# The inverse deviation of the heads in the first attention: a power on GpSimd, or a root on ScalarE and a reciprocal on VectorE

## The chip, the cores and the metric

The kernel runs as one program on 1 core of one Trainium2 chip. The metric is the device time of one execution in microseconds (us); lower is better. In the profile PE is TensorE (PEld its weight loads), ACT is ScalarE, DVE is VectorE, POOL is GpSimd and SP is SyncE.

## The reference

Four layers run one after the other over 8 sequences of 256 tokens, 256 columns wide, with a residual addition and a normalisation after each: an attention with 16 heads of 16 columns, a feed-forward layer of 1024 hidden units, an attention with 32 heads, and a layer of experts. The change lies in the first attention alone:

```python
def layernorm(x, scale, bias, eps=1e-05):
    m = jnp.mean(x, axis=-1, keepdims=True)
    v = jnp.var(x, axis=-1, keepdims=True)
    return (x - m) * jax.lax.rsqrt(v + eps) * scale + bias

def polynomial_attention(q, k, v, degree, is_causal):     # degree 4
    a = jnp.einsum('bhnd,bhmd->bhnm', q, k) ** degree
    if is_causal:
        a = jnp.tril(a)
    denom = jnp.sum(a, axis=-1, keepdims=True)
    return jnp.einsum('bhnm,bhmd->bhnd', a / denom, v)

    q = apply_rope(q, cos, sin)
    k = apply_rope(k, cos, sin)
    ...
    q = layernorm(q, ln_scale, ln_bias)      # over the 16 columns of each head
    k = layernorm(k, ln_scale, ln_bias)
    out = polynomial_attention(q, k, v, DEGREE, True)
```

So each token has 16 heads of q and 16 of k, and each of them has an inverse deviation of its own, rsqrt(v + eps).

## The kernel before

**Tiling.** The first two layers run interleaved in one stretch, from the start to about 390 us. One iteration `i` (0 to 7) treats one sequence of 256 tokens, laid on 128 partitions as two tiles. The deviations of a sequence are then a tile of 128 partitions x 64 columns (2 tiles x q and k x 16 heads). It is held in `hvar` (sums of squares) and `hrs` (what is made of them), two pieces of the buffer `small`.

**Order.** The order on every engine is written out by hand: an iteration has 8 slots `p`, one for each pair of heads, and `slot(i, p)` on PE, ACT and DVE lists what that engine does in it. Each engine works its list strictly in this order, and waits at semaphores. Slot p of iteration i holds:

- the attention of sequence i: PE forms the scores of two heads (L710, L711), ACT squares them (`square`, L1285), POOL cuts the causal triangle (`masks`, L2228, two instructions a slot), and ACT or DVE squares again (`quartic`, L1268 on ACT and L1725 on DVE, in turns), then PE mixes the values (L728)
- the feed-forward layer of sequence i - 2, from iteration 2 on, one tile m of hidden units a slot: PE `gate_up` (12 matmuls, L437 to L439), ACT `silu` (L1297), DVE `product` (L1737), ACT `hidden_hi` (L1304), DVE `hidden_lo` (L1743), PE `down`
- the preparation of sequence i + 1. On DVE: rotation (slots 0, 1), mean and `centre` (slot 1, L1689), `variance` (slot 2, L1694, after ACT's squares L1241), `normalised` (end of slot 3, L1698 and L1699), `times_scale` (slot 4, L1703), `plus_bias` (slot 4, L1707), the parts for the transposes (slots 5 and 6, with ACT's `head_hi_parts`, L1255, in slot 5)

PE's `gate_up(m)` waits for `product(m - 1)`, since both use one bank of PSUM, and its `down` waits for `hidden_lo`.

**The deviation before.** `deviation(b)` is one square root on ACT (L1246), at the end of slot 3, and `normalised(b)` on DVE takes the reciprocal of it (L1698) before it multiplies (L1699). ACT's functions come from tables; the root and the silu aren't in one table, so a table load stands ahead of a root that follows a silu (L1246), and ahead of the silu that follows it (L1297). In slot 4 that silu stands behind the copies of the slot.

**GpSimd.** POOL's list is: constants; eight parts of the feed-forward weights, `raw_part(j)`, each split into a high and a low half (L2172 and L2177); two constants more; then the masks of all slots, with a few small things between: `x1_rstd` (L2219, L2221; after the masks of slot 3, from iteration 3 on) and `layernorm_rstd` (L2193, L2196; after those of slot 6), which form inverse deviations of whole rows as a sum and a power of exponent -0.5 on 128x2 tiles. The last layer does the same on 128x4 tiles (`layernorm3`: L2333, L2334, L2336, L2339), where L2336 is the power and L2339 a plain product.

**Start.** Sequence 0 is prepared ahead of iteration 0, with no attention beside it: `variance(0)`, `deviation(0)`, `normalised(0)` and so on, one after the other, until PE can turn the first heads.

Of the kernel before, what the change touches and what calls it, by code (L numbers as in the profile page):

```python
# [22 lines left out]
ALU = mybir.AluOpType  # L23
ACT = mybir.ActivationFunctionType
# [11 lines left out]
EPS = 1e-5  # L36
# [4 lines left out]
H0, D0 = 16, 16  # L41
# [50 lines left out]
def program(nc, x, rope, ln, aw0, wu1, aw2, rel, wu3, router, sel, out):  # L92
    with ExitStack() as ctx:
# [126 lines left out]
        minus_half = small[:, 56:120]  # L220
        hsum = small[:, 120:184]
        hvar = small[:, 184:248]
        hrs = small[:, 248:312]
        mneg = small[:, 312:320]
        eps_col = small[:, 320:321]
# [143 lines left out]

        PARTS = {1: TILES1, 2: TILES1 + len(AW2_ORDER)}  # L370
        LOADS = {1: 0, 2: len(AW2_ORDER)}
        IN_STEPS = 13
        OUT_STEPS = {0: 4, 2: 6}
        LOADS3 = LOADS[2] + 3 * iterations[2]
        PARTS3 = PARTS[2] + 3 * iterations[2]
# [232 lines left out]
        def _(pe):  # L608
# [15 lines left out]
            def qk(f, b, t):  # L624

                tok = slice(P * t, P * (t + 1))
                for k in range(KT):
                    m = product3(pe, ps[:, b_qk(f, b, t), :], XT_a[0][:, k, tok], XT_a[1][:, k, tok],
                                 AW[:, 0, k, 0:512], AW[:, 1, k, 0:512], k == 0, k == KT - 1)
                m.then_inc(qk_ready[f], 1)  # L630

            def v(f, b):

                for t in range(2):
                    tok = slice(P * t, P * (t + 1))
                    for k in range(KT):
                        m = product3(pe, ps[:, b_v(f, b), S * t:S * (t + 1)], XT_a[0][:, k, tok], XT_a[1][:, k, tok],
                                     AW[:, 0, k, 512:768], AW[:, 1, k, 512:768], k == 0, k == KT - 1)
                m.then_inc(v_ready[f], 1)
# [54 lines left out]
            def first_layer():  # L694
# [80 lines left out]
                def dense(i, p):  # L775

                    left = n - 1 - i
                    if p == 0:
                        if left:
                            pe.wait_ge(in_step, IN_STEPS * (i + 1) + 3)  # L780
                            qk(0, i + 1, 1)
# [7 lines left out]
                    if p == 2 and left:  # L789
                        pe.wait_ge(in_step, IN_STEPS * (i + 1) + 6)  # L790
                        v(0, i + 1)
# [402 lines left out]
        def _(act):  # L1194
# [37 lines left out]
            def first_layer():  # L1232
# [4 lines left out]
                n = iterations[0]  # L1237

                def centred_squares(b):
                    act.wait_ge(in_step, IN_STEPS * b + 8)  # L1240
                    act.square(SQ, CEN).then_inc(cen_squared, 1)  # L1241

                def deviation(b):

                    act.wait_ge(in_step, IN_STEPS * b + 9)
                    act.activation(hrs, hvar, ACT.Sqrt, scale=1.0 / D0, bias=eps_col).then_inc(head_std, 1)  # L1246

                def head_hi_parts(b):

                    act.wait_ge(in_step, IN_STEPS * b + 13)  # L1250
                    n5 = SQ.rearrange("p (t w h d) -> p t w h d", t=2, w=2, h=H0)
                    for w, (dst, places) in enumerate(((QS, (0, 2)), (KS, (0, 1)))):
                        d5 = dst.rearrange("p (t h s d) -> p t h s d", t=2, h=H0, s=4)
                        for s in places:
                            act.copy(d5[:, :, :, s, :], n5[:, :, w]).then_inc(split_hi[0], 1)  # L1255
# [6 lines left out]
                def quartic(i, p, first):  # L1262

                    act.wait_ge(masked, H0 // 2 * i + p + 1)
                    if p >= 4 or not first:

                        act.wait_ge(mixed0, H0 // 4 * i + p // 2 - 1)
                    act.square(P4(p), U(p)).then_inc(quartic_odd, 1)  # L1268
# [6 lines left out]
                def square(i, p):  # L1275

                    act.wait_ge(score_ready[0], H0 // 2 * i + p + 1)
                    if p >= 2 or i:

                        if p % 2:  # L1280
                            act.wait_ge(quartic_odd, H0 // 4 * i + p // 2)
                        else:
                            act.wait_ge(quartic_even, H0 // 4 * i + p // 2)
                    b = score_bank(i, p)
                    act.square(U(p), ps[:, b:b + 2, 0:384]).then_inc(squared, 1)  # L1285
# [6 lines left out]
                def silu(m):  # L1292

                    act.wait_ge(gate_ready[1], m + 1)
                    if m >= 2:
                        act.wait_ge(prod_ready[1], m - 1)
                    act.activation(sg[:, m % 2, :], ps[:, gate_bank(m), 0:S], ACT.Silu).then_inc(silu_ready[1], 1)  # L1297

                def hidden_hi(m):

                    act.wait_ge(prod_ready[1], m + 1)
                    if m >= 2:
                        act.wait_ge(down_done[1], m - 1)
                    act.copy(HT_1[:, m % 2, 0, :], hf[:, m % 2, :]).then_inc(hid_hi[1], 1)  # L1304
# [31 lines left out]
                def slot(i, p):  # L1336

                    m = H0 // 2 * (i - LAG1) + p - 1
                    square(i, p)
                    if p == 2 and i < n - 1:  # L1340
                        centred_squares(i + 1)
                    if m >= 1:
                        hidden_hi(m - 1)
                    if p % 2 == 0 and (p or i):
                        quartic(i, p - 1, not i)
                    if p not in (4, 5) and m >= 0:
                        silu(m)
                    dense(i, p)
                    if p in (4, 5) and m >= 0:
                        silu(m)  # L1350
                    if p == 3 and i < n - 1:
                        deviation(i + 1)

                x_hi(0, 0)
                act.wait_ge(aw0_raw_rest, 16)
                act.copy(AW[:, 0, :, 512:1024], aw0_in[:, :, 512:1024]).then_inc(aw0_hi, 1)
                stage_v(0, 0)
                centred_squares(0)
                x_hi(0, 1)
                deviation(0)  # L1360
                head_hi_parts(0)
                for q in range(2):
                    turned_heads(0, q)
# [183 lines left out]
        def _(dve):  # L1547
# [3 lines left out]
            def step(count, value, m, alone=False):  # L1551

                m.then_inc(count, 1)
                dve.wait_ge(count, value)
                if alone:
                    apart(dve)
# [87 lines left out]
            def first_layer():  # L1644
# [16 lines left out]
                n = iterations[0]  # L1661
                rh = ROT.rearrange("p (n d) -> p n d", d=D0)
                ch = CEN.rearrange("p (n d) -> p n d", d=D0)
                sh = SQ.rearrange("p (n d) -> p n d", d=D0)
                full = [P, 4 * H0, D0]
# [14 lines left out]
                def rotated(b):  # L1680

                    dve.wait_ge(in_step, IN_STEPS * b + 6)
                    step(rope_added, b + 1, dve.tensor_tensor(ROT, ROT, ROT2, ALU.add))
# [10 lines left out]
                    dve.tensor_reduce(hvar, sh, AX_X, ALU.add).then_inc(in_step, 1)  # L1694

                def normalised(b):
                    dve.wait_ge(head_std, b + 1)
                    step(in_step, IN_STEPS * b + 10, dve.reciprocal(hrs, hrs))  # L1698
                    step(in_step, IN_STEPS * b + 11, dve.tensor_tensor(ch, ch, hrs.unsqueeze(2).to_broadcast(full), ALU.mult))  # L1699

                def times_scale(b):
                    step(in_step, IN_STEPS * b + 12,
                         dve.tensor_tensor(ch, ch, lnt[:, 0:D0].unsqueeze(1).to_broadcast(full), ALU.mult))  # L1703

                def plus_bias(b):
                    step(in_step, IN_STEPS * b + 13,
                         dve.tensor_tensor(sh, ch, lnt[:, D0:2 * D0].unsqueeze(1).to_broadcast(full), ALU.add))  # L1707

                def lo_parts(b, w):
# [449 lines left out]
        def _(pool):  # L2159
# [45 lines left out]
            def raw_part(j):  # L2205

                pool.wait_ge(raw_loaded[j // 4], 64)
                split_hi_part(j, WU[:, j, 0, :], raw_tile[j % RAW1])
                split_lo_part(j, WU[:, j, 1, :], WU[:, j, 0, :], raw_tile[j % RAW1])
# [6 lines left out]
            def x1_rstd(b):  # L2216
# [3 lines left out]
                pool.wait_ge(rstd_step, b + 1)  # L2220
                pool.tensor_tensor(rstd1, rstd1, minus_half[:, 0:2], ALU.pow).then_inc(ffn_rstd, 1)  # L2221

            def masks(i, p):

                pool.wait_ge(squared, H0 // 2 * i + p + 1)
                for block in (0, 2):
                    u = U(p)[:, :, P * block:P * (block + 1)]
                    m = pool.affine_select(out=u, in_=u, compare_op=ALU.is_ge, fill=0.0, base=0,  # L2228
                                           pattern=[[0, 2], [1, P]], channel_multiplier=-1)
                m.then_inc(masked, 1)  # L2230

            aw = AW[:].rearrange("p a b c -> p a (b c)")
            n = iterations[0]
            for j in range(TILES1):
                raw_part(j)
            pool.wait_ge(bias_ready, 1)
            pool.wait_ge(aw0_ready, 2)
            pool.memset(filler[:, :, 0:E + 1], 0.0).then_inc(filler_ready, 1)
            pool.iota(filler[:, :, E + 1:ROW].bitcast(I32), [[P, FILLERS], [0, 1]], 2 * T, 1).then_inc(filler_ready, 1)
            for i in range(n):  # L2240
                for p in range(H0 // 2):
                    masks(i, p)
                    if p == 3 and i > LAG1:
                        x1_rstd(i - LAG1 - 1)
                    if p == 6 and i:
                        layernorm_rstd(0, i - 1, 2)
                    if p == 4 and i == n - 2:
                        pool.wait_ge(qk_ready[0], 2 * n)
                        aw2_part(0)
                    if p == 1 and i == n - 1:  # L2250
                        aw2_part(1)
# [169 lines left out]
```

## Time and profile before

| | |
|---|---|
| median of 3 runs | 1075.96 us (1069.68 to 1077.04) |
| the profiled execution | 1073.16 us, of which 1071.1 us is the span of the trace |
| busy: PE, PEld, DVE, ACT, POOL | 84%, 68%, 67%, 64%, 27% of the span |
| granted TensorE clock, mean | 0.952 of full speed |
| the interleaved first two layers | 0 to about 390 us |

A busy share is an average over the whole span. What a change is worth has to be read in the stretch where it works, by which wait ends last there. Times in the rows are us from the start of the span, unless ns is named.

### The profile page before, as it was taken

How to read it: one execution, taken by the hardware profiler on the slowest of the kernel's cores; microseconds unless marked ns; L12 is line 12 of the kernel's file. 1: busy time of each engine (PE TensorE's matmuls, PEld its weight loads, DVE VectorE, ACT ScalarE, POOL GpSimd, SP SyncE). 2: the span in 40 equal slices, each digit the busy share in tenths (PEclk: the TensorE clock that was granted, in tenths of full speed). 3: DMA queues.
4: the chain of work that ended last, by engine and by line, in shares of the span. 5: the costliest groups of instructions: out<-in, count | busy, mean ns of one | idle time of the engine just before them, and what ended most of it. 6: DMA issues, size and time to landing. Idle time of an engine off the chain costs nothing.

```text
span 1071.1 us, 21733 instructions
## 1 busy us (share of the span) xinstructions
PE 898.5 (84%) x7200; PEld 725.5 (68%) x7200; DVE 722.2 (67%) x2090; ACT 683.4 (64%) x1472; POOL 290.9 (27%) x377
## 2 busy tenths in 40 slices
PE   3466888988889898889898989898988899799993
PEld 2345777877778787566565656566655688688882
DVE  4768767767775556778788878787877553265446
ACT  2366757666576335888888888887987423266633
POOL 3834322223233210200202010111111217434445
PEclk9688999999999999999999999999999999899995
DMA  6020220210000010110202020201011302244452
GB/s 200 7 61 1 69 70 11 70 41 1 21 21 21 21 41 22 50 25 2 61 0 60 0 60 0 60 0 51 2 51 32 105 16 100 80 114 112 114 185 81
DMA packets 58545, 54.56 MB, mean 51 GB/s; under 512 B 17921, under 2 KB 54017, under 8 KB 58466
## 3 DMA queue, kind: packets, MB, share of 16 engines
q1 hardware_dynamic: 55058, 44.18, 14.2%
q0 software_dynamic: 3408, 9.34, 2.6%
q8 instruction: 47, 0.77, 0.3%
q14 instruction: 32, 0.26, 0.1%
HBM read 32.85 MB, written 20.65 MB: 50 GB/s over the span
## 4 chain that ended last, share of the span: by engine, by line
PE 50%; DVE 20%; ACT 13%; issue 11%; POOL 3%; DMA 1%; DVEq 0%; ACTq 0%; SPq 0%; POOLq 0%
PE ps L437 10%; PE ps L438 8%; PE ps L439 8%; ACT G L1401 6%; PE ps L937 5%; PE ps L655 4%; PE ps L954 3%; POOL xs L2317 3%; DVE G L1876 3%; PE ps L925 2%; PE ps L728 2%; ACT G L1411 2%; PE ps L670 1%; ACT RT L1226 1%; PE ps L1117 1%
## 5 line engine op out<-in xcount | busy, mean ns | idle before, releaser
L1401 ACT ACTIVATE G<-G,small 128x256 f32<-128x256 f32 x512 | 231.3, 507 | 54.4 <-DVE small L1876 53.0
L1876 DVE CUSTOM_DVE_ANT_0 G<-ps,nb 128x256 f32<-128x256 f32 x512 | 190.9, 419 | 74.6 <-PE ps L925 73.1
L937 PE MATMUL ps<-ident,G 128*128 128x128 f32 x1024 | 161.8, 288 | 39.6 <-ACT G L1401 36.9
L937 PEld LDWEIGHTS ps<-ident,G 128*128 128x128 f32 x1024 | 112.2, 143 | 75.9 <-issue 27.5
L437 PE MATMUL ps<-WU 128*128 128x256 f32 x384 | 120.4, 313 | 36.2 <-DVE wu_rows L1737 24.5
L2228 POOL TENSOR_SCALAR_AFFINE_SELECT G<-G 128x256 f32<-128x256 f32 x128 | 79.3, 643 | 181.2 <-ACT G L1285 181.2
L1411 ACT COPY G<-ps 128x512 f32<-128x512 f32 x192 | 111.2, 579 | 11.3 <-PE ps L937 11.0
L438 PE MATMUL ps<-WU 128*128 128x256 f32 x384 | 111.4, 290 | 0.0
L439 PE MATMUL ps<-WU 128*128 128x256 f32 x384 | 111.2, 290 | 0.0
L437 PEld LDWEIGHTS ps<-WU 128*128 128x128 f32 x384 | 75.8, 197 | 44.2 <-issue 28.5
L2193 POOL TENSOR_SCALAR small<-small 128x2 f32<-128x2 f32 x16 | 7.1, 443 | 351.7 <-DVE small L1573 351.7
L655 PE MATMUL ps<-ident,RT 128*128 128x128 f32 x512 | 71.9, 287 | 18.9 <-DVE RT L1716 18.1
L655 PEld LDWEIGHTS ps<-ident,RT 128*128 128x128 f32 x512 | 59.5, 146 | 27.1 <-DVE RT L1716 13.4
L438 PEld LDWEIGHTS ps<-WU 128*128 128x128 f32 x384 | 76.2, 199 | 0.2
L439 PEld LDWEIGHTS ps<-WU 128*128 128x128 f32 x384 | 76.1, 198 | 0.0
L1285 ACT ACTIVATE G<-ps 128x768 f32<-128x768 f32 x64 | 52.0, 813 | 33.9 <-PE ps L711 33.6
L954 PE MATMUL ps<-G 128*32 128x256 f32 x1024 | 70.3, 393 | 0.8 <-ACT G L1411 0.8
L925 PE MATMUL ps<-RT 32*128 32x256 f32 x512 | 64.6, 329 | 5.5 <-DVE small L1876 2.9
L925 PEld LDWEIGHTS ps<-RT 32*128 32x128 f32 x512 | 38.1, 184 | 39.6 <-issue 25.1
L1297 ACT ACTIVATE wu_rows<-ps 128x256 f32<-128x256 f32 x64 | 24.4, 382 | 58.9 <-PE ps L439 58.9
L1737 DVE TENSOR_TENSOR wu_rows<-ps,wu_rows 128x256 f32<-128x256 f32 x64 | 26.8, 418 | 49.0 <-ACT wu_rows L1297 39.1
L1204 ACT CAST RT<-ps 128x512 fp32r<-128x512 f32 x64 | 36.9, 577 | 29.7 <-PE ps L655 29.7
(239 smaller groups left out, 2257.1 us busy)
## 6 DMA issues: line engine op xcount, KB each, us to landing
xs<-G SPq DMA_DIRECT2D x8, 645.0 KB, 6.5
G<-xs SPq DMA_DIRECT2D x39, 128.0 KB
G<-in_x SPq DMA_DIRECT2D x16, 256.0 KB, 2.8
G<-x SPq DMA_DIRECT2D x16, 256.0 KB, 3.1
wu_rows<-yy SPq DMA_DIRECT2D x8, 512.0 KB, 8.5
x<-G SPq DMA_DIRECT2D x15, 256.0 KB, 3.0
wu_rows<-in_wu SPq DMA_DIRECT2D x8, 384.0 KB, 4.8
wraw<-in_wu SPq DMA_DIRECT2D x8, 256.0 KB, 2.9
```

What stands on the lines that cost most here:

```text
L437: pe.matmul(o, lh, rh, start=start, stop=False, skip_group_check=True)
L438: pe.matmul(o, lh, rl, start=False, stop=False, skip_group_check=True)
L439: return pe.matmul(o, ll, rh, start=False, stop=stop, skip_group_check=True)
L655: m = pe.transpose(ps[:, bank, S * g + P * t:S * g + P * (t + 1)], w[:, t, 2 * n + g, :], ident[:])
L925: m = pe.matmul(ps[:, SCORE_BANKS[n % 3], S * t:S * (t + 1)], QT[r, g, P * t:P * (t + 1)], KTT[r, g, :], start=True, stop=True, tile_posit ...
L937: m = pe.transpose(ps[:, 2 + h % 2, S * kt + P * t:S * kt + P * (t + 1)], prob(h)[:, t, P * kt:P * (kt + 1)], ident[:])
L954: m = pe.matmul(ps[32 * j:32 * j + 32, MIX_BANK, S * (quad % 2):S * (quad % 2 + 1)], vp[:, kt, at:at + 32], probT(h)[:, kt, :], start=kt = ...
L1285: act.square(U(p), ps[:, b:b + 2, 0:384]).then_inc(squared, 1)
L1401: m = act.activation(prob(h)[:, t, :], prob(h)[:, t, :], ACT.Exp, scale=-1.0, bias=mneg[:, k:k + 1])
L1411: act.copy(probT(h), halves(2 + h % 2)).then_inc(probT_act, 1)
L1876: m = dve.tensor_tensor_reduce(prob(h)[:, t, :], ps[:, SCORE_BANKS[h % 3], S * t:S * (t + 1)], nbv[:, t, :], 1.0, -FMIN, ALU.add, ALU.min, ...
L2228: m = pool.affine_select(out=u, in_=u, compare_op=ALU.is_ge, fill=0.0, base=0, pattern=[[0, 2], [1, P]], channel_multiplier=-1)
```

## The change

The root on ACT goes away, and with it the reciprocal on DVE. POOL gets a new function `deviation(b)`: a TENSOR_SCALAR that forms v/16 + eps (128x64), and a TENSOR_TENSOR with the power of exponent -0.5 (128x64). DVE's `normalised(b)` waits for the second of them. `deviation(0)` stands between the third and the fourth of POOL's eight weight parts, `deviation(i + 1)` behind the masks of slot 3 of iteration i, ahead of `x1_rstd`. The number of steps that `in_step` counts falls from 13 to 12 for each sequence.

```diff
-                def deviation(b):
-
-                    act.wait_ge(in_step, IN_STEPS * b + 9)
-                    act.activation(hrs, hvar, ACT.Sqrt, scale=1.0 / D0, bias=eps_col).then_inc(head_std, 1)
-
...
-                    if p == 3 and i < n - 1:
-                        deviation(i + 1)
-
...
-                deviation(0)
                 head_hi_parts(0)
...
                 def normalised(b):
-                    dve.wait_ge(head_std, b + 1)
-                    step(in_step, IN_STEPS * b + 10, dve.reciprocal(hrs, hrs))
-                    step(in_step, IN_STEPS * b + 11, dve.tensor_tensor(ch, ch, hrs.unsqueeze(2).to_broadcast(full), ALU.mult))
+                    dve.wait_ge(head_std, 2 * b + 2)
+                    step(in_step, IN_STEPS * b + 10, dve.tensor_tensor(ch, ch, hrs.unsqueeze(2).to_broadcast(full), ALU.mult))
...
+            def deviation(b):
+
+                pool.wait_ge(in_step, IN_STEPS * b + 9)
+                pool.tensor_scalar(hrs, hvar, 1.0 / D0, EPS, ALU.mult, ALU.add).then_inc(head_std, 1)
+                pool.wait_ge(head_std, 2 * b + 1)
+                pool.tensor_tensor(hrs, hrs, minus_half, ALU.pow).then_inc(head_std, 1)
+
...
             for j in range(TILES1):
                 raw_part(j)
+                if j == 2:
+                    deviation(0)
...
                     masks(i, p)
+                    if p == 3 and i < n - 1:
+                        deviation(i + 1)
                     if p == 3 and i > LAG1:
                         x1_rstd(i - LAG1 - 1)
```

POOL's list in iteration 3, before, from `layernorm_rstd` in slot 6 of iteration 2 to the masks of slots 4 to 6 (AFFINE_SELECT; the ten ahead are those of slot 7 and of slots 0 to 3, L2219 and L2221 are `x1_rstd`):

```order
L2193 TENSOR_SCALAR small<-small 128x2
L2196 TENSOR_TENSOR small<-small 128x2
L2228 AFFINE_SELECT G<-G 128x2x128 x10
L2219 TENSOR_SCALAR small<-small 128x2
L2221 TENSOR_TENSOR small<-small 128x2
L2228 AFFINE_SELECT G<-G 128x2x128 x6
```

The same place now (L2216 and L2218 are the new `deviation`, L2209 and L2211 are `x1_rstd`):

```order
L2183 TENSOR_SCALAR small<-small 128x2
L2186 TENSOR_TENSOR small<-small 128x2
L2225 AFFINE_SELECT G<-G 128x2x128 x10
L2216 TENSOR_SCALAR small<-small 128x64
L2218 TENSOR_TENSOR small<-small 128x64
L2209 TENSOR_SCALAR small<-small 128x2
L2211 TENSOR_TENSOR small<-small 128x2
L2225 AFFINE_SELECT G<-G 128x2x128 x6
```

Two instructions on 128x64 now stand ahead of `x1_rstd` and of the masks of slot 4.

ACT's list in iteration 2, before, from the silu of slot 3 to the square of slot 5 (L1285 squares scores, L1304 is `hidden_hi`, L1268 the quartic, L1204, L1260 and L1200 copy heads and x):

```order
L1297 ACTIVATE wu_rows<-ps 128x256
L1209 COPY G<-ps 128x512
L1246 ACT_TABLE_LOAD
L1246 ACTIVATE small<-small 128x64
L1285 ACTIVATE G<-ps 128x768
L1304 CAST WU<-wu_rows 128x256
L1268 ACTIVATE ring<-G 128x768
L1204 CAST RT<-ps 128x512
L1260 CAST RT<-ps 128x512
L1200 CAST RT<-ps 128x512
L1297 ACT_TABLE_LOAD
L1297 ACTIVATE wu_rows<-ps 128x256
```

The same place now (L1280, L1299, L1263, L1204, L1255 and L1200 are those copies and squares, L1292 is the silu):

```order
L1292 ACTIVATE wu_rows<-ps 128x256
L1209 COPY G<-ps 128x512
L1280 ACTIVATE G<-ps 128x768
L1299 CAST WU<-wu_rows 128x256
L1263 ACTIVATE ring<-G 128x768
L1204 CAST RT<-ps 128x512
L1255 CAST RT<-ps 128x512
L1200 CAST RT<-ps 128x512
L1292 ACTIVATE wu_rows<-ps 128x256
```

The root and both table loads are gone from the iteration; one load is left in all of the list ahead of the first silu. PE's list is the same in both kernels.

## Rows read from the trace of the kernel before

**Rows 1.** Page: the span, and the busy time of each engine.

```profile
span 1071.1 us, 21733 instructions
PE 898.5 (84%) x7200; PEld 725.5 (68%) x7200; DVE 722.2 (67%) x2090; ACT 683.4 (64%) x1472; POOL 290.9 (27%) x377
```

**Rows 2.** Timeline of DVE, iteration 4: start us, us, instruction [idle before].

```profile
209.70 1.21 DVE L1694 TENSOR_REDUCE small<-G 128x64 f32<-128x1024 f32 x1
...
214.27 0.55 DVE L1698 RECIPROCAL small<-small 128x64 f32<-128x64 f32 x1
214.85 1.23 DVE L1699 TENSOR_TENSOR G<-G,small 128x1024 f32<-128x1024 f32 x1
...
216.54 1.42 DVE L1703 TENSOR_TENSOR G<-G,lnt 128x1024 f32<-128x1024 f32 x1
219.94 0.42 DVE L1737 TENSOR_TENSOR wu_rows<-ps,wu_rows 128x256 f32<-128x256 f32 x1 [1.99 <-issue]
```

**Rows 3.** Timeline of ACT, slot 4 of iteration 4.

```profile
218.18 1.28 ACT L1297 ACT_TABLE_LOAD   x1
```

**Rows 4.** Groups by line, ACT: busy us, mean ns | idle before.

```profile
L1246 ACT ACT_TABLE_LOAD x6 | 7.7, 1283 | 0.1
L1297 ACT ACT_TABLE_LOAD x6 | 7.7, 1283 | 0.1
```

**Rows 5.** Timeline of PE, slot 5 of iteration 4.

```profile
220.52 0.35 PE L437 MATMUL ps<-WU 128*128 128x256 f32 x1 [2.00 <-DVE wu_rows L1737]
```

**Rows 6.** Windows, PE: stretch, us, busy (instructions), granted clock, DMA share, GB/s.

```profile
227.00:231.00 4.00, 3.86 (x20) 0.57 0.00 0
231.00:237.00 6.00, 6.00 (x61) 1.00 0.02 4
```

**Rows 7.** Timeline of POOL, slots 3 and 4 of iteration 4.

```profile
210.68 1.48 POOL L2228 TENSOR_SCALAR_AFFINE_SELECT G<-G 128x256 f32<-128x256 f32 x2 [4.16 <-ACT G L1285]
212.14 0.38 POOL L2219 TENSOR_SCALAR small<-small 128x2 f32<-128x2 f32 x1
212.60 0.71 POOL L2221 TENSOR_TENSOR small<-small 128x2 f32<-128x2 f32 x1
215.43 1.45 POOL L2228 TENSOR_SCALAR_AFFINE_SELECT G<-G 128x256 f32<-128x256 f32 x2 [2.12 <-ACT G L1285]
```

**Rows 8.** Groups by line and shape, POOL.

```profile
L2177 POOL TENSOR_TENSOR WU<-wu_rows,WU 128x768 fp32r<-128x768 f32 x8 | 16.0, 1998 | 0.6
L2196 POOL TENSOR_TENSOR small<-small 128x2 f32<-128x2 f32 x16 | 11.5, 722 | 1.3
...
L2336 POOL TENSOR_TENSOR small<-small 128x4 f32<-128x4 f32 x4 | 4.1, 1037 | 0.0
...
L2339 POOL TENSOR_TENSOR small<-small 128x4 f32<-128x4 f32 x4 | 0.8, 200 | 0.6
```

**Rows 9.** Timeline of the start: POOL's third weight part, DVE's multiplication, first masks.

```profile
26.59 1.81 POOL L2177 TENSOR_TENSOR WU<-wu_rows,WU 128x768 fp32r<-128x768 f32 x1
...
29.93 2.22 DVE L1699 TENSOR_TENSOR G<-G,small 128x1024 f32<-128x1024 f32 x1
...
49.80 0.78 POOL L2228 TENSOR_SCALAR_AFFINE_SELECT G<-G 128x256 f32<-128x256 f32 x2 [2.49 <-ACT G L1285]
```

**Rows 10.** Timeline of iterations 0 and 1: masks of slot 3, and `normalised`.

```profile
59.99 0.79 POOL L2228 TENSOR_SCALAR_AFFINE_SELECT G<-G 128x256 f32<-128x256 f32 x2 [4.64 <-ACT G L1285]
...
61.27 1.23 DVE L1699 TENSOR_TENSOR G<-G,small 128x1024 f32<-128x1024 f32 x1
...
88.48 0.76 POOL L2228 TENSOR_SCALAR_AFFINE_SELECT G<-G 128x256 f32<-128x256 f32 x2 [5.12 <-ACT G L1285]
...
92.41 1.23 DVE L1699 TENSOR_TENSOR G<-G,small 128x1024 f32<-128x1024 f32 x1
```

**Rows 11.** Timeline of iteration 6: masks of slot 3, `product` of slot 4.

```profile
300.02 1.48 POOL L2228 TENSOR_SCALAR_AFFINE_SELECT G<-G 128x256 f32<-128x256 f32 x2 [4.17 <-ACT G L1285]
...
308.80 0.42 DVE L1737 TENSOR_TENSOR wu_rows<-ps,wu_rows 128x256 f32<-128x256 f32 x1 [1.51 <-issue]
```

More of the change, by code:

```diff
@@ L371, in program @@
         LOADS = {1: 0, 2: len(AW2_ORDER)}
-        IN_STEPS = 13
+        IN_STEPS = 12
         OUT_STEPS = {0: 4, 2: 6}
@@ L1241, in centred_squares @@
                     act.square(SQ, CEN).then_inc(cen_squared, 1)
-                def deviation(b):
-                    act.wait_ge(in_step, IN_STEPS * b + 9)
-                    act.activation(hrs, hvar, ACT.Sqrt, scale=1.0 / D0, bias=eps_col).then_inc(head_std, 1)
                 def head_hi_parts(b):
-                    act.wait_ge(in_step, IN_STEPS * b + 13)
+                    act.wait_ge(in_step, IN_STEPS * b + 12)
                     n5 = SQ.rearrange("p (t w h d) -> p t w h d", t=2, w=2, h=H0)
@@ L1696, in normalised @@
                 def normalised(b):
-                    dve.wait_ge(head_std, b + 1)
-                    step(in_step, IN_STEPS * b + 10, dve.reciprocal(hrs, hrs))
-                    step(in_step, IN_STEPS * b + 11, dve.tensor_tensor(ch, ch, hrs.unsqueeze(2).to_broadcast(full), ALU.mult))
+                    dve.wait_ge(head_std, 2 * b + 2)
+                    step(in_step, IN_STEPS * b + 10, dve.tensor_tensor(ch, ch, hrs.unsqueeze(2).to_broadcast(full), ALU.mult))
                 def times_scale(b):
-                    step(in_step, IN_STEPS * b + 12,
+                    step(in_step, IN_STEPS * b + 11,
                          dve.tensor_tensor(ch, ch, lnt[:, 0:D0].unsqueeze(1).to_broadcast(full), ALU.mult))
                 def plus_bias(b):
-                    step(in_step, IN_STEPS * b + 13,
+                    step(in_step, IN_STEPS * b + 12,
                          dve.tensor_tensor(sh, ch, lnt[:, D0:2 * D0].unsqueeze(1).to_broadcast(full), ALU.add))
```

## The prediction

> **What bounds the kernel now.** I read the page first: over the whole span PE is busy 84%, DVE 67%, ACT 64% and POOL 27% [rows 1]. PE's matmuls set the pace on the whole and POOL looks free, but a share over the span says nothing of one wait, so I went to the stretch where the deviations are made and read the engines' timelines slot by slot.
>
> In iteration 4, `variance` ends at 209.70 + 1.21 = 210.91. DVE then has other work of slots 2 and 3, and takes up the reciprocal at 214.27 without having waited; the multiplication follows at 214.85 [rows 2]. So the root isn't waited for there. What is waited for comes a slot later. On ACT the silu of slot 4 stands behind a table load of 1.28 us [rows 3], DVE's `product` sits idle 1.99 us for that silu and starts at 219.94 [rows 2], and PE sits idle 2.00 us for `product` until 220.52 [rows 5]. That is one exposed wait in each of iterations 2 to 6, and 1.28 us of it are the table load. In iterations 0 and 1, without a feed-forward layer, and at the start, DVE's row of operations on 128x1024 sets the end: `normalised` starts at 61.27 and 92.41 [rows 10] and at 29.93 [rows 9].
>
> **What goes.** Before there are twelve table loads of 1283 ns, six ahead of the root and six ahead of the silu [rows 4]; eleven go. Those ahead of the root lie under PE's work of slot 3 and give nothing. Of those ahead of the silu the first stays; the other five are the exposed ones, 5 x 1.28 = 6.4 us at most. The reciprocal (0.55 us, eight times) goes from DVE [rows 2].
>
> **What comes: the price of the power.** The trace has no power on 128x64, so I bound it. A power on 128x2 takes 722 ns, one on 128x4 takes 1037 ns [rows 8]: 315 ns more for two columns, about 158 ns a column, on a fixed part of 722 - 315 = 407 ns. A plain product on 128x4 takes 200 ns [rows 8], so it is the power itself that costs by the column. On 64 columns: 407 + 64 x 158 = 10.5 us, my value. From below, a price that doesn't grow at all: 1.04 us, the 128x4 row. From above, all of the 128x2 row but a plain instruction's 200 ns charged to its two columns: 261 ns a column, 64 x 0.261 + 0.2 = 16.9 us. I take 10.5 because it is the slope between two measured sizes of the same instruction, and 64 lies beyond both in the same direction.
>
> The GPSIMD Engine Reference of the Trainium skill (Elementwise, side by side) counts some 2.6 cycles of 1.2 GHz for an element of a two-input operation, whatever it computes; by it 64 columns are about 0.14 us over a short instruction, an estimate from that page, and the sum would be that of the first rival below. The plain subtraction on 128x768 takes 1998 ns [rows 8], 2.6 ns a column, near what that rule says; the power's 158 ns a column is far from it.
>
> The TENSOR_SCALAR ahead of the power has no row on 128x64 either. I give it the 0.46 us from the start of `x1_rstd`'s sum to the start of its power (212.14 to 212.60) [rows 7]; its length on 128x2 was 0.38, so it may be some tenths off.
>
> **Where it lies.** Together 0.46 + 10.5 = 11.0 us, and POOL starts them when the masks of slot 3 end. Call X the power.
>
> - Start: the third weight part ends at 26.59 + 1.81 = 28.40, so the power ends at 39.4, and `normalised(0)` moves from 29.93 to 39.4 [rows 9]: 9.4 us, all on the path. Five weight parts behind it on POOL move by 11.0; the first masks had waited 2.49 us for ACT [rows 9], which covers the 1.6 us more.
> - Iteration 0: masks end at 60.78, the power at 71.7, against 61.27: 10.5 us. Iteration 1: 89.24, 100.2, against 92.41: 7.8 us [rows 10]. DVE's row behind it is the path there, so nothing takes it up.
> - Iteration 4: masks end at 212.16, the power at 223.1. Behind `normalised` on DVE stand `hidden_lo` (PE's `down` waits for it), `times_scale` and `product`: from the start of `normalised` to the end of `times_scale` 216.54 + 1.42 - 214.85 = 3.11 us, then `product` 0.42 [rows 2]. So `product` ends 0.46 + 10.5 + 0.04 + 3.11 + 0.42 = 14.5 us after the masks. Before it ended at 220.36, 8.2 us after them [rows 2, 7]. Shift: 6.3 us, the table load's 1.28 already in it, since the silu is then long done. Iterations 2, 3 and 5 are taken like it: 4 x 6.3 = 25.2. Iteration 6: masks end 301.48, `product` 309.22 [rows 11], 7.7 us; shift 6.8.
> - POOL itself: `x1_rstd` (212.14 to 213.31) and the masks of slot 4 (1.45 us) now follow the power [rows 7]: 223.1 + 1.2 + 1.45 = 225.8, before `product` ends at 226.7, and the quartic that wants them is behind that on DVE. No second stall, but with a POOL queue 1 us longer there would be.
>
> Sum: 9.4 + 10.5 + 7.8 + 25.2 + 6.8 = 59.7 us, or 8X - 24.3. Then the clock. From 227 to 231 the granted clock is 0.57 of full speed, near the lower of its levels (1.2 GHz), with 20 matmuls in 4 us, after the two waits of slots 4 and 5; behind it 61 run in 6 us at 1.00 [rows 6]. Such a stretch costs about 4 x 0.43 = 1.7 us. Each stall now leaves PE without work for some 6 to 10 us; I add 1 us for each of seven, as most iterations already hold one such stretch: 7 us.
>
> The profiled execution took 1073.16 us; 1073.2 + 59.7 + 7 = 1140 us. It lies 2.8 us under the median of the runs shown (1075.96), within their scatter.
>
> **The rivals.**
>
> 1. The power hardly grows with the columns. X = 1.04: start 0, iteration 0 +1.0, iteration 1 -0.6 (the reciprocal), five times -1.28: -6.0 us, 1067 us. For it: 10 us for 64 columns is long beside every other row of POOL, and the plain row's 2.6 ns a column. Against it: 1037 against 722 ns. This is the side of no change or a small gain; it decides below X of about 3 us. By ScalarE: Activation LUTs (Table sets) of the Trainium skill a switch of sets is to cost about 2.7 us, a wait behind the load included; five of them would make this rival about 1060 us by an estimate from that page. In the row the silu's load takes 1.28 us and `product` follows it closely [rows 2, 3], so 1.28 is used.
> 2. The columns are cheaper on a long row, a loop that fills. X = 5.9, halfway: 47.2 - 24.3 + 4 = 27 us, 1100 us.
> 3. The upper bound, X = 16.9: 135.2 - 24.3 + 7 = 118 us, 1191 us.
> 4. The exposed wait only moves: with X of 3 to 5 us DVE's stall in slot 3 takes the place of the wait for the silu in slot 4, and the result is 1073 to 1090 us. It needs X near 4, for which no row speaks.
>
> **How the numbers follow.** The forecast (X from 9 to 13, about 1121 to 1160 us) 0.70; rival 1 0.10; rivals 2 and 4 together 0.10; rival 3 and all above 1160 0.10. The time is that of the forecast. The range leaves out rival 1 and the ends of 2 and 3: 1098 to 1180 us. A measurement of this kernel can tell about 1% from no change, some 11 us: faster needs rival 1 and more gain than its rows show, 0.03; same is rival 1 and the low end of rival 4, 0.09; slower 0.88.
>
> **What would show it.** In the profile after: the POOL row of the new TENSOR_TENSOR on 128x64, near 10.5 us, eight times; DVE's multiplication by `hrs` idle before each, for POOL, some 8 to 10 us; no table load but the first two of ACT's stretch; PE idle about 8 us in slot 4, then a stretch at the lower clock; the masks of slot 4 not waited for. It is wrong if the power's row is under 3 us, or if the stall is long and PE has work left under it, which would be a cover that I haven't seen.

## The result, and the profile after

| | before | after |
|---|---|---|
| median | 1076.08 us (1069.29 to 1081.05, 10 runs) | 1160.5 us (1158.49 to 1169.89, 10 runs) |
| ratio to before, 95% interval | | 1.0811 [1.0772, 1.085] |
| the profiled execution | 1073.16 us | 1164.06 us |
| span of the trace | 1071.1 us | 1162.3 us |
| granted TensorE clock, mean | 0.952 | 0.914 |

The kernel is 8.1% slower. The page after, where [rows 1] stood:

```profile
span 1162.3 us, 21722 instructions
PE 921.1 (79%) x7200; PEld 740.6 (64%) x7200; DVE 715.6 (62%) x2082; ACT 666.9 (57%) x1453; POOL 379.7 (33%) x393
```

PE does the same 7200 matmuls and is busy 22.6 us longer with them (4.8 of it in the second attention, 365.7 for 360.9), POOL 88.8 us longer with 16 instructions more. POOL is still the least busy engine of the five, at 33%.

POOL after, slots 3 and 4 of iteration 4, where [rows 7] stood, and the group of the power:

```profile
256.42 1.48 POOL L2225 TENSOR_SCALAR_AFFINE_SELECT G<-G 128x256 f32<-128x256 f32 x2 [4.16 <-ACT G L1280]
257.99 0.29 POOL L2216 TENSOR_SCALAR small<-small 128x64 f32<-128x64 f32 x1
258.36 10.55 POOL L2218 TENSOR_TENSOR small<-small 128x64 f32<-128x64 f32 x1
268.89 0.22 POOL L2209 TENSOR_SCALAR small<-small 128x2 f32<-128x2 f32 x1
269.19 1.56 POOL L2211 TENSOR_TENSOR small<-small 128x2 f32<-128x2 f32 x1
270.72 1.67 POOL L2225 TENSOR_SCALAR_AFFINE_SELECT G<-G 128x256 f32<-128x256 f32 x2
```

```profile
L2218 POOL TENSOR_TENSOR small<-small 128x64 f32<-128x64 f32 x8 | 84.4, 10556 | 0.7
```

The power takes 10.55 us. On DVE the multiplication by `hrs`, which had no wait in [rows 2], now waits for it, and `product` follows:

```profile
268.95 1.23 DVE L1689 TENSOR_TENSOR G<-G,small 128x1024 f32<-128x1024 f32 x1 [8.86 <-POOL small L2218]
270.21 0.43 DVE L1733 TENSOR_TENSOR WU<-wu_rows,WU 128x256 fp32r<-128x256 f32 x1
270.55 1.22 DVE L1693 TENSOR_TENSOR G<-G,lnt 128x1024 f32<-128x1024 f32 x1
271.80 0.42 DVE L1727 TENSOR_TENSOR wu_rows<-ps,wu_rows 128x256 f32<-128x256 f32 x1
```

Before, PE had two waits of some length in this iteration, the 2.00 us of [rows 5] and one of 2.17 us for the next `product`:

```profile
227.14 0.55 PE L437 MATMUL ps<-WU 128*128 128x256 f32 x1 [2.17 <-DVE wu_rows L1737]
```

Now it waits 7.52 us, not for `product` but one step earlier, for `hidden_lo`. That is the pattern over the feed-forward iterations, as the sums of PE's waits from 130 to 410 us show behind it (us in total, times, the longest):

```profile
270.69 0.58 PE L437 MATMUL ps<-WU 128*128 128x256 f32 x1 [7.52 <-DVE WU L1733]
```

```profile
PE ps L437 <- DVE WU L1733: 38.4, 5, 7.9
PE ps L437 <- DVE wu_rows L1727: 13.5, 10, 2.5
```

Where the 91.2 us of span came from, read off the starts of the multiplication by `hrs` on DVE and of the exponentials on ACT:

| stretch | longer by | predicted |
|---|---|---|
| start, to the first multiplication (29.93, now 39.62) | 9.7 | 9.4 |
| iteration 0 (61.27, now 80.62) | 9.7 | 10.5 |
| iteration 1 (92.41, now 120.11) | 8.3 | 7.8 |
| iterations 2 to 6 (to 304.18, now 378.14), and up to the second attention | 46.8 | 32.0, and 7 for the clock |
| second attention, first to last exponential (415.1, now 433.3) | 18.2 | 0 |
| the rest | -1.5 | 0 |

Iteration i multiplies for sequence i + 1, so the multiplication at 304.18 is that of iteration 6. Up to the second attention 74.5 us were added where 66.7 were forecast, and behind it, where the diff changes nothing, another 18.2.

### The profile page after: what moved, and what is told of

The parts are those of the page before. It is cut to its first block, busy times and chain, and to the rows that moved or that the text cites. A ratio compares the mean times of both kernels' runs of the same rounds, so it can differ in the third digit from the quotient of the medians.

```text
span 1162.3 us, 21722 instructions
## 1 busy us (share of the span) xinstructions
PE 921.1 (79%) x7200; PEld 740.6 (64%) x7200; DVE 715.6 (62%) x2082; ACT 666.9 (57%) x1453; POOL 379.7 (33%) x393
## 4 chain that ended last, share of the span: by engine, by line
PE 41%; DVE 18%; POOL 13%; ACT 13%; issue 11%; DMA 2%; DVEq 1%; SPq 0%; ACTq 0%; POOLq 0%
PE ps L437 8%; POOL small L2218 7%; PE ps L439 7%; PE ps L438 7%; ACT G L1392 6%; PE ps L655 4%; PE ps L937 4%; DVE G L1866 3%; PE ps L954 3%; POOL xs L2318 3%; PE ps L925 2%; ACT G L1402 2%; PE ps L728 1%; ACT RT L1226 1%; PE ps L1117 1%
## 5 line engine op out<-in xcount | busy, mean ns | idle before, releaser
L437 PE MATMUL ps<-WU 128*128 128x256 f32 x384 | 124.2, 323 | 65.3 <-DVE WU L1733 40.0
L437 PEld LDWEIGHTS ps<-WU 128*128 128x128 f32 x384 | 78.6, 205 | 73.6 <-DVE WU L1733 45.4
L439 PE MATMUL ps<-WU 128*128 128x256 f32 x384 | 114.3, 298 | 0.0
L438 PE MATMUL ps<-WU 128*128 128x256 f32 x384 | 114.2, 298 | 0.0
L655 PE MATMUL ps<-ident,RT 128*128 128x128 f32 x512 | 77.2, 300 | 36.5 <-DVE RT L1706 35.7
L1280 ACT ACTIVATE G<-ps 128x768 f32<-128x768 f32 x64 | 52.0, 812 | 88.0 <-PE ps L711 87.8
L655 PEld LDWEIGHTS ps<-ident,RT 128*128 128x128 f32 x512 | 64.8, 156 | 46.0 <-issue 23.3
L2218 POOL TENSOR_TENSOR small<-small 128x64 f32<-128x64 f32 x8 | 84.4, 10556 | 0.7
L438 PEld LDWEIGHTS ps<-WU 128*128 128x128 f32 x384 | 79.5, 207 | 0.2
L439 PEld LDWEIGHTS ps<-WU 128*128 128x128 f32 x384 | 79.2, 206 | 0.0
L954 PE MATMUL ps<-G 128*32 128x256 f32 x1024 | 73.3, 407 | 0.8 <-ACT G L1402 0.8
L2353 POOL DMA_INDIRECT yy<-G x39 | 37.2, 955 | 67.1 <-ACT G L1486 67.1
L1204 ACT CAST RT<-ps 128x512 fp32r<-128x512 f32 x64 | 36.9, 577 | 36.6 <-PE ps L655 36.6
```

The source lines that it names most:

```text
L437: pe.matmul(o, lh, rh, start=start, stop=False, skip_group_check=True)
L438: pe.matmul(o, lh, rl, start=False, stop=False, skip_group_check=True)
L439: return pe.matmul(o, ll, rh, start=False, stop=stop, skip_group_check=True)
L655: m = pe.transpose(ps[:, bank, S * g + P * t:S * g + P * (t + 1)], w[:, t, 2 * n + g, :], ident[:])
L954: m = pe.matmul(ps[32 * j:32 * j + 32, MIX_BANK, S * (quad % 2):S * (quad % 2 + 1)], vp[:, kt, at:at + 32], probT(h)[:, kt, :], start=kt = ...
L2218: pool.tensor_tensor(hrs, hrs, minus_half, ALU.pow).then_inc(head_std, 1)
```

## The clock inside the stalled iterations

An iteration with feed-forward layer takes 43.5 to 46.6 us before and 52.8 to 54.6 after, from one multiplication by `hrs` to the next; a typical one takes 44.7 and 54.5. Its PE windows, before and then after (stretch, us, PE busy and instructions, granted clock, DMA share, GB/s):

```profile
214.90:259.60 44.70, 38.90 (x330) 0.96 0.08 25
```

```profile
269.00:323.50 54.50, 43.01 (x328) 0.84 0.06 20
```

The same matmuls are busy 43.0 us in place of 38.9. Split up, the iteration after shows where:

```profile
267.00:276.00 9.00, 5.31 (x26) 0.50 0.07 25
276.00:281.00 5.00, 2.97 (x30) 0.84 0.02 8
281.00:287.00 6.00, 5.54 (x26) 0.50 0.00 0
287.00:293.00 6.00, 6.00 (x57) 0.96 0.04 8
```

Behind the wait of 7.52 us PE works at 0.50, its level of 1.2 GHz, gets most of the clock back from 276 to 281, waits once more (2.49 us, for `product` of slot 5) and is at 0.50 again until 287: 26 matmuls in 6 us there, 57 in the 6 us behind it. In [rows 6] one such stretch stood; here there are two, and the first is longer.

What one such stretch costs can be read in the kernel before, where one iteration, with the same two waits of 2.00 and 2.17 us, kept the clock. It takes 43.5 us in place of 44.7, so the stretch is worth 1.2 us:

```profile
171.30:214.85 43.55, 37.73 (x330) 1.00 0.16 49
```

Why the same wait costs the clock in one iteration and not in the other isn't shown. The distance from the end of the masks of slot 3 to the end of `product` was 8.2 us and is 14.3 us: 6.1 us, where the prediction had 6.3. The other 3.7 us of the 9.8 I put down to the clock; fill, below, tests it.

## Experiments

First the places: is it the power, or the list of instructions that it changed? DVE's list is eight instructions shorter after than before (2090 to 2082, the eight reciprocals), and behind the interleaved layers that list holds a loop of five turns. In the second attention after, DVE had waits that the profile puts down to nothing ("issue"):

```profile
596.75 0.43 DVE L1866 CUSTOM_DVE_ANT_0 G<-ps,nb 128x256 f32<-128x256 f32 x1 [3.71 <-issue]
598.83 0.69 DVE L1876 COPY G<-ps 128x512 f32<-128x512 f32 x1 [1.30 <-issue]
654.75 0.42 DVE L1866 CUSTOM_DVE_ANT_0 G<-ps,nb 128x256 f32<-128x256 f32 x1 [3.62 <-issue]
```

They are one pass of the loop apart. The queue that brings instructions moved more packets, over the span before and then after:

```profile
q14 instruction: 32, 0.26, 0.1%
```

```profile
q14 instruction: 53, 0.43, 0.1%
```

**pad**: the changed kernel, with one small copy on DVE for each sequence, so that its list has its old length.

```diff
-                    step(rope_added, b + 1, dve.tensor_tensor(ROT, ROT, ROT2, ALU.add))
+                    step(rope_added, 2 * b + 1, dve.tensor_tensor(ROT, ROT, ROT2, ALU.add))
...
+                    step(rope_added, 2 * b + 2, dve.tensor_copy(pad_col, eps_col))
                     dve.wait_ge(head_std, 2 * b + 2)
```

> The changed kernel with one small copy (128x1) put back on DVE for each sequence, ahead of its wait for the power, so that DVE's list is again as long (1440 instructions) as in the kernel before; the copy lies inside a wait of 9 us. Theory A (place of DVE's code): the 18 us that the second attention lost (415 to 433 us from its first to its last exponential) come from the eight instructions that left DVE's list ahead of its loop, which moved where the loop's code lies; then this kernel has no waits of 3.7 us on 'issue' there, about 12 instruction packets on queue 14 instead of 33 in that stretch, and takes 1160 - 18 = 1142 us. Theory B (the second attention is slow because the whole kernel stands otherwise in time, transfers or clock): the stretch stays at 433 us and the time at 1160 us.

Measured: 1148.72 us (4 runs), 1.0709 [1.0665, 1.0753]; span 1142.7. The second attention takes 418.0 us in place of 433.3, the issue waits are gone, and the packets are back:

```profile
q14 instruction: 33, 0.27, 0.1%
```

Eight useless copies make the kernel faster, by 1.0% in the ratios (their intervals don't touch), 11.8 us in the medians; in the profiled executions the second attention alone is 15.3 us shorter.

**norecip**: the kernel before, without the reciprocal, so that the heads are multiplied by the deviation and not by its inverse; the root, and all of ACT's and POOL's work, stay. The steps that `in_step` counts are renumbered as in the change.

```diff
-                    step(in_step, IN_STEPS * b + 10, dve.reciprocal(hrs, hrs))
```

> The kernel before, root on ScalarE and all, with only the reciprocal and its step taken out (the heads are then multiplied by the deviation, not divided by it): DVE's list is 1432 instructions as in the changed kernel, everything on GpSimd and ScalarE as before. Theory A: the waits on 'issue' of 3.7 us appear in the second attention although no power is there, four to five of them, some 18 us; the reciprocals give back at most 0.6 us at the start and in iterations 0 and 1, so 1076 + 18 - 1.5 = about 1092 us. Theory B: 1075 us, the second attention at 415 us.

Measured: 1092.07 us (4 runs), 1.0191 [1.0139, 1.0243]; the second attention takes 432.8 us, 17.7 more than before. The stretch ahead of it is 2 us longer (the table load ahead of the exponentials at 417.97 for 415.95). Issue waits and packets came with it:

```profile
DVE G L1885 <- issue: 5.7, 4, 1.5
```

```profile
q14 instruction: 52, 0.43, 0.1%
```

Less work on DVE, and nothing else, costs 1.9%. The issue waits are shorter than expected here: none is of 3.7 us, the longest is 1.5, and they sum to 5.7 us where the stretch is 17.7 us longer. In the kernel after they sum to 12.8 of 18.2. So they mark the place and don't account for all of its time. Together with pad it settles that the 18 us of the second attention belong to the missing eight instructions and not to the power.

**plus8** and **plus24**: the kernel before with one or three small copies more for each sequence, 8 or 24 in all, to see whether the old length was a lucky one.

```diff
...
+                    step(rope_added, 2 * b + 2, dve.tensor_copy(pad_col, eps_col))
                     dve.wait_ge(head_std, b + 1)
```

> The kernel before with the small copy (128x1) of pad added on DVE for each sequence: DVE's list is 1448 instructions instead of 1440. Theory A (place of DVE's code, seen with 1432): if only a shift one way lays the loop badly, this stays at 1074 us with 12 or 13 instruction packets in the second attention; if any shift does, it gains the waits of 3.7 us too, 1092 us. Theory B (something of the missing reciprocal itself): 1074 us as well, so this run tells only the two forms of A apart.

> The same with three copies for each sequence: 1464 instructions on DVE. The copies are 0.14 us each, 24 of them, of which at most those of the start and of iterations 0 and 1 are on the path: 1 us. If the packets of instructions in the second attention stay at 12 or 13, 1075 us; if they rise to some 30, about 1092 us.

Measured: 1076.03 us, 0.9984 [0.996, 1.0009], and 1077.15 us, 0.999 [0.9966, 1.0014] (10 runs each); second attention 415.3 and 418.0 us, 12 packets in it as before. Moving the loop further back costs nothing. Of the four lengths run, only the shorter one does.

**pow32** and **pow2**: pad, with the power on 32 and on 2 of the 64 columns only.

```diff
-                pool.tensor_tensor(hrs, hrs, minus_half, ALU.pow).then_inc(head_std, 1)
+                pool.tensor_tensor(hrs[:, 0:32], hrs[:, 0:32], minus_half[:, 0:32], ALU.pow).then_inc(head_std, 1)
```

The lines are pow32's; pow2 has 0:2 in place of 0:32. The columns left out keep v/16 + eps.

> As pad, with the power of 32 of the 64 columns (the others keep v/16 + eps). X should be 0.41 + 32 x 0.158 = 5.5 us. By my sum's steps: start +4.4, iteration 0 +5.4, iteration 1 +2.7, iterations 2 to 5 +1.3 each, iteration 6 +1.8, together 19.5 us, and the clock 0 to 10 us: 1093 to 1103 us. Rival (time linear in X between the runs with 2 and with 64 columns, 1063 and 1149 us at 0.72 and 10.55 us): 1105 us. Rival (the waits of the clock come with any stall): over 1110 us.

> As pad, but the power is taken of the first 2 of the 64 columns only (the other 62 keep v/16 + eps), so its price X falls from 10.55 to 0.72 us and all else of the change stays. Theory: X is what costs, and without it the change would give what rival 1 said: five table loads of 1.28 us off the path, the rest near nothing: about 1070 us, 6 us under the kernel before. Rival: the hand-over to GpSimd and the queue behind it cost something by themselves (masks of slot 4 and x1_rstd behind it): 1076 us or more.

The power's group in each, pow32 and then pow2:

```profile
L2220 POOL TENSOR_TENSOR small<-small 128x32 f32<-128x32 f32 x8 | 43.5, 5436 | 0.7
```

```profile
L2220 POOL TENSOR_TENSOR small<-small 128x2 f32<-128x2 f32 x8 | 5.6, 697 | 0.7
```

Measured: 1098.98 us (4 runs), 1.0197 [1.014, 1.0254], and 1063.21 us (7 runs), 0.9898 [0.9862, 0.9933]. The power's length alone, everything else equal, takes the kernel from 1.0% faster through 2.0% to 7.1% slower. These two rows and those of 128x4 (1.04 us) and 128x64 (10.55 us) lie on one line: (10.56 - 0.70) / 62 = 0.159 us a column, and (5.44 - 0.70) / 30 = 0.158.

The GPSIMD Engine Reference of the Trainium skill (Elementwise, side by side) counts 2.6 cycles an element for `tensor_tensor`, as the least that reading two inputs takes. At 1.2 GHz these are 2.2 ns a column, an estimate from that page. The weight part's 2.6 ns a column in [rows 8] is near it. The power is some sixty times dearer a column than the weight part, so the measurement decides against using that count as its price.

**fill**: pad, with 56 transposes on PE into a scratch bank in slot 4, behind the last dense work ahead of the wait; they wait for `squared` and take 6.28 us of the idle time.

```diff
+                        if p == 4 and m >= 1 and i < n - 1:
+                            pe.wait_ge(squared, pairs * i + p + 1)
+                            for _ in range(FILL_MM):
+                                pe.transpose(ps[:, 1, 384:512], ident[:], ident[:])
```

FILL_MM is 56.

> As pad, with 56 idle transposes of 128x128 on PE in slot 4 of iterations 2 to 6, behind a wait for the square of slot 4, into columns that nobody reads: some 6.4 us of work inside PE's wait of 7.5 us. Theory C (clock): of the some 10 us that each such iteration loses, 3.6 us are matmuls at the lower clock after the wait; with PE kept busy the granted clock stays at 1.00 and each iteration gets 2 to 3.5 us back: 10 to 17 us under pad. Rival D: the iteration is longer for its dependencies alone (heads, context and silu behind the late product), the clock lies beside other waits: no change or, if the transposes outlast the wait, some us slower than pad.

Measured: 1137.49 us (6 runs), 1.0609 [1.0563, 1.0656], 11.2 us under pad. In the spans it is 17.3 us, of which 4.1 lie in the second attention (413.9 for 418.0); that stretch scatters so between kernels that share its code (413.9 to 422.3 us in those with DVE's list not shortened). Two iterations of fill, then of pad:

```profile
210.60:261.40 50.80, 45.19 (x386) 0.97 0.14 42
261.40:312.60 51.20, 45.29 (x387) 0.97 0.07 22
```

```profile
214.50:266.00 51.50, 39.77 (x328) 0.90 0.13 42
266.00:318.60 52.60, 40.98 (x328) 0.89 0.06 21
318.60:373.30 54.70, 42.62 (x324) 0.84 0.03 11
```

More work on PE, faster kernel: with the clock held at 0.97 an iteration takes 51.0 us, 6.3 more than the 44.7 of before at 0.96, which is the stall's own term. Without it pad's take 51.5 to 54.7.

The size is less sure than the direction: fill's profiled execution is the fastest of its six, at 1127.14 us with a mean granted clock of 0.947, while four of the others have 0.934 to 0.936. All of them lie above pad's, whose four have 0.911 to 0.916.

**noload**: the kernel before, with ACT's root an identity, so that no table load is needed in the iterations; the reciprocal and every order stay.

```diff
-                    act.activation(hrs, hvar, ACT.Sqrt, scale=1.0 / D0, bias=eps_col).then_inc(head_std, 1)
+                    act.activation(hrs, hvar, ACT.Identity, scale=1.0 / D0, bias=eps_col).then_inc(head_std, 1)
```

> The kernel before with the root on ScalarE replaced by the identity of the same line (v/16 + eps, no root), which needs no table of its own: the eleven table loads go and nothing else does (reciprocal, DVE's and GpSimd's lists stay; ScalarE's list is 11 shorter). Theory: only the five loads ahead of the silu of slot 4 are on the path, 5 x 1.28 = 6.4 us: 1074 - 6.4 = about 1067 us; most of what the 2-column power gained (10 us) is this. Rival: the later silu and product of slot 5 and the clock take it back, 1074 us; or the eleven loads all count, 14 us, 1060 us.

Measured: 1066.28 us (8 runs), 0.9905 [0.9872, 0.9937]. That is what the removed loads could bring at most: 10.2 us by the ratio and 10.3 by the span (1060.8), where five loads of 1.28 us are 6.4. Two of its iterations:

```profile
169.20:211.30 42.10, 37.68 (x330) 1.00 0.16 51
211.30:254.70 43.40, 39.02 (x330) 0.96 0.08 26
```

At the same clock each is 1.3 to 1.4 us shorter than its like before (42.1 for 43.5 at 1.00, 43.4 for 44.7 at 0.96), which is the load itself. The clock adds 1.2 us in one iteration, from 254.70 on, which keeps 1.00 where before had 0.96. Up to the second attention the gain is 8.8 us; the second attention takes 1.3 us longer, and 2.8 us come behind it, where the two kernels are the same. What brings those isn't traced.

**silu4** and **silu45**: the kernel before with all its loads, root and reciprocal, but the silu moved ahead of ACT's copies of heads and x in slot 4, or in slots 4 and 5. In the code the silu of these two slots stood behind them.

```diff
-                    if p not in (4, 5) and m >= 0:
+                    if p != 5 and m >= 0:
                         silu(m)
                     dense(i, p)
-                    if p in (4, 5) and m >= 0:
+                    if p == 5 and m >= 0:
                         silu(m)
```

The lines are silu4's; silu45 has the silu ahead of them in every slot.

> The kernel before, correct, with ScalarE's silu of slot 4 put ahead of the three copies of that slot, in iterations 2 to 7. The table load and the silu then end some 1.4 us sooner, product needs not wait 2.0 us, PE's wait of 2.00 us shrinks to about 0.6 us. Theory: the exposed part of the table load can be won by order alone, 5 x 1.3 = 6.5 us: 1067 us. Rival: the copies (heads of q and k, x) come 1.7 us later and PE waits for them in slot 5 or 6 instead: 1074 us or slower.

> As silu4, and the silu of slot 5 ahead of the context's copy and of the four copies of the next heads (2.2 us). If PE's wait of 2.2 us in slot 6 and the stretch at 0.57 of the clock behind it go too, some 2 to 3 us more in each of five iterations: 1054 to 1060 us. Rival: DVE's product of slot 5 stands behind its subtraction for the context and doesn't start sooner, and the heads of the next sequence come later: no gain over silu4.

Measured: 1064.91 us (6 runs), 0.9897 [0.9852, 0.9941], and 1054.15 us (1052.05 to 1055.65, 6 runs), 0.9787 [0.9746, 0.9829]. Slots 4 and 5 of iteration 4 in silu45, ACT, then DVE, then PE:

```profile
210.47 1.28 ACT L1297 ACT_TABLE_LOAD   x1
211.77 0.38 ACT L1297 ACTIVATE wu_rows<-ps 128x256 f32<-128x256 f32 x1
```

```profile
212.24 0.42 DVE L1737 TENSOR_TENSOR wu_rows<-ps,wu_rows 128x256 f32<-128x256 f32 x1 [0.24 <-DVE G L1703]
```

```profile
212.81 0.36 PE L437 MATMUL ps<-WU 128*128 128x256 f32 x1 [0.24 <-DVE wu_rows L1737]
```

The load is still there, and nobody waits behind it: PE waits 0.24 us where it waited 2.00 in [rows 5]. From 100 to 330 us PE's waits for `product`, before and then in silu45:

```profile
PE ps L437 <- DVE wu_rows L1737: 22.5, 15, 2.5
```

```profile
PE ps L437 <- DVE wu_rows L1737: 4.7, 15, 0.7
```

```profile
208.90:249.60 40.70, 37.64 (x330) 1.00 0.09 27
```

The iteration takes 40.7 us at the full 2.4 GHz, against 44.7 at 0.96 and 43.5 at 1.00 before. So 2.8 of the 4.0 us are the waits themselves, and 1.2 the clock. The change set out to remove the loads; their place in ACT's order was what cost.

**silu45_noload**: silu45 with the root an identity, as in noload.

> silu45 with the root replaced by the identity, as in noload, so that its ten or eleven table loads go. In silu45's profile product of slot 4 no longer waits for the silu (0.24 us, for DVE's own work). Theory: order has taken the loads off the path, and removing them adds nothing: 1054 us. Rival: ScalarE is still the one that sets slots 3 and 4, and the loads are worth 0.3 to 1.3 us each in five iterations: 1048 to 1052 us.

Measured: 1054.02 us (4 runs), 0.9766 [0.972, 0.9812], the same as silu45. With the silu in that order the eleven table loads are worth nothing that these runs can tell, which is to some 4 us. By ScalarE: Activation LUTs of the Trainium skill (What ACT_TABLE_LOAD costs) each switch to a different set is to cost about 2.7 us, of which 1283 ns are the load; the trace has the load at that length and the silu 0.02 us behind it (210.47 + 1.28, 211.77), and the rest of that cost in no row here.

## Why the prediction was right, and where not

- **The price of the power** was right: 10.5 us predicted from the slope between 128x2 and 128x4, 10.55 measured. It was the number on which all hung. The three rivals with another price (1.04, 5.9, 16.9 us) fall by that row, and the fourth with them.
- **The TENSOR_SCALAR ahead of it** was put at 0.46 us, start to start. It is 258.36 - 257.99 = 0.37.
- **Where it lies** was right in start, iterations 0 and 1: 9.7, 9.7 and 8.3 us for 9.4, 10.5 and 7.8. In iteration 4 the step from masks to `product` moved by 6.1 us for 6.3, with the table load's saving in it.
- **The start on POOL**: the first masks' wait of 2.49 us [rows 9] was to cover the 1.6 us by which the weight parts behind the power slip further. They run at 58.35 with no wait, so that cover was used up too, and iteration 0 came out at 9.7 us all the same.
- **PE's wait** was reckoned to the end of `product`. It ends at `hidden_lo`, which stands between the multiplication and `times_scale` and had never been waited for long. That changes the name and not the sum, since PE stops again or works slowly until `product` is there.
- **The masks of slot 4** were to keep their cover, by a margin of 0.9 us. They end at 270.72 + 1.67 = 272.39 and `product` at 272.22, so the margin was used up: `x1_rstd` took 1.56 us for its power and not 0.71. No stall is seen to come of it; the quartic isn't up on DVE before 274.36.
- **The clock term** was mis-sized: "I add 1 us for each of seven", 7 us. The stretch of [rows 6], put at 1.7 us, is worth 1.2 by the two iterations of before. What was added up to the second attention beyond the stalls is 74.5 - 59.7 = 14.8 us, and a steady iteration has 3.7. In iteration 4 the long stall is followed by two stretches at the low level, one behind itself and one behind the next wait of 2.49 us, which begins with the clock barely back. That the stall sets off both is read from that one sequence. fill shows the stall's idle time as the cause of the extra time: with PE kept at work in it the iteration is 6.3 us longer than before, and not 6.8 to 10.0 as in pad.
- **The reciprocal** was the step that failed. The prediction took it off DVE at no other effect ("goes from DVE") and gave the second attention no term. Its absence costs 18 us there in the profiled execution; norecip shows that it does so alone (17.7 us), pad that putting eight instructions back undoes 15.3 of it. A gain of 8 x 0.55 = 4.4 us of DVE time at most, of which norecip shows 1.2 us up to iteration 1 (the multiplication at 91.25 for 92.41), was paid for four times over.
- **The first rival's time** was 1067 us. pow2, with a power of 0.70 us near its 1.04, ran at 1063.21, 10 us under its before where the rival had 6.0; in noload too the loads were worth 10 and not the 6.4 us of their own time. The direction of the main case didn't rest on it.
- **The sum** came out 24 us short: 1140 against 1164.06 in the profiled execution, which is 7.8 for the clock and 18.2 for DVE's loop, less 1.5 and roundings. Both misses have the same sign, so no error hid another; that 1160.5 still lies in the range of 1098 to 1180 us is owed to its width. It stands at the very end of the "1121 to 1160 us" given for X of 9 to 13, though X was 10.55. The 1121 follows for X = 9 only without the clock's 7 us; with them it is 1128.

What stays open is how the shorter list of DVE makes the loop dear. The issue waits come once a pass and the instruction packets rise from 12 to 33 in that stretch; that both go with the length in all kernels run is shown. That the turns fetch instructions again which at the other lengths are at hand is an argument from it. In after, four passes are 4.6 us longer each in the mean (57.2 to 58.3 for 52.4 to 53.6), and the profile names waits of 1.3 to 3.7 us on DVE for it; the rest is not traced.

## What to carry to other kernels

Price a new instruction by the slope of its own kind on its own engine over two sizes, not by the plain operations beside it, and then look for who waits behind it: an engine at 27% can set the pace of all. Before an operation is replaced to get rid of a wait, see whether another order of the same instructions hides it: two moved silus brought 2.1% here, and left the loads no cost that the runs can tell. And if the time changes in a stretch that the diff doesn't touch, change the length of an instruction list by a few idle instructions before looking for a cause elsewhere.

## What the hardware showed that I had not expected

- POOL's power costs 0.158 us a column on 128 partitions over all of 2 to 64 columns (0.70, 5.44 and 10.55 us for 2, 32 and 64), with no gain on long rows.
- Eight instructions fewer ahead of a loop on DVE cost 12 to 19 us of the kernel by the medians (pad against after, norecip against before), and some 20 instruction packets more; 8 and 24 more cost nothing.
- Work without use on PE (56 transposes, 6.28 us in each stall) made the kernel 11 us faster by the medians; in the profiled executions the clock stayed at 0.97 in place of 0.84 to 0.90.
- Two waits of about 2 us removed from an iteration bring 4.0 us (44.7 to 40.7): 2.8 at the same clock of 1.00 (43.5 to 40.7), and 1.2 for a stretch at 0.57 that no longer follows them.
